# Router logits from the un-normed residual, routing during the next batch, and a slot table in DRAM filled by PoolE transfers

## What was changed

1. The router's logits are made from `xs` before it is normed: TensorE turns `xs` and multiplies with the router's weights; VectorE then multiplies by the scale `s2` and adds `shifted`, the column sums of the weights (`wsum`, two matmuls with ones at the start) times `n2`. The turning no longer waits for the normed rows.
2. The order on all three engines follows the pair number `g`; a batch is routed, chosen and placed in the course of the next one. The last batch's rows are all normed by ScalarE.
3. For batches 0 to 2 the one-hot tables and slot matmuls go. VectorE makes `place_at`, and PoolE writes each token's number into a table in DRAM (`slot_tokens`, cleared first) by indirect transfers, 16 a batch, each of 128 four-byte numbers. The sync queue reads the table back into `taken`. Batch 3 alone goes through the one-hot tables, and its result is added.

```diff
--- before.py
+++ after.py
@@ -41,6 +41,7 @@
 
 OUT_OF_RANGE = float(1 << 20)
 NO_SLOT = float(1 << 16)
+NO_PLACE = float(1 << 21)
 SPLITS = 3
 
 
@@ -162,6 +163,7 @@
     PAIRS = J // 2
 
     hn_rows = nc.dram_tensor("normed_rows", [T, D + EXTRA], F32).ap()
+    slot_tokens = nc.dram_tensor("slot_tokens", [E * CAP, 1], F32).ap()
     out_rows = out.rearrange("b s d -> (b s) d")
 
     ctx = ExitStack()
...
@@ -279,7 +280,10 @@
         slot = se("slot", [P, TOP_K * J], I32)
         digit = se("digit", [P, 2, TOP_K * J], I32)
         digit_f = se("digit_f", [P, 2, TOP_K * J])
-        token = se("token", [P, TOP_K * J])
+        place_at = se("place_at", [P, B - 1, TOP_K * J], I32)
+        token = se("token", [P, B, TOP_K * J])
+        wsum = se("wsum", [P, E])
+        shifted = se("shifted", [P, J, E])
         ed = se("ed", [P, B, J])
         extra = se("extra", [P, B, J, EXTRA])
         taken = se("taken", [P, E * YT])
@@ -315,7 +319,8 @@
         p_tot = ps[:, 2, 0:2 * E].rearrange("p (a e) -> p a e", a=2)
         p_slot = ps[:, 2, P:P + E * YT]
 
-        p_lg = [ps[:, 3 if b + 1 < B else 6, 0:J * E].rearrange("p (j e) -> p j e", j=J) for b in range(B)]
+        p_lg = ps[:, 3, 0:J * E].rearrange("p (j e) -> p j e", j=J)
+        p_ws = ps[:, 6, 0:E]
         p_t = [ps[:, 4 + i, :].rearrange("p (j k t) -> p j k t", j=2, k=KD) for i in range(2)]
         p_x = [ps[:, 6 + i, :].rearrange("p (j d) -> p j d", j=2) for i in range(2)]
         p_g = [ps[:, 2 * i, :] for i in range(2)]
...
@@ -409,6 +420,15 @@
         STEPS = KF * NC
         EARLY = 3
 
+        def turned_at(g):
+
+            first = PAIRS
+            if g < first:
+                return []
+            if g <= first + 2:
+                return [2 * (g - first), 2 * (g - first) + 1]
+            return [g - 1]
+
         def made_before(e, c):
 
             if c == 0:
@@ -458,6 +478,8 @@
 
             for n in range(NSTAGE):
                 load_piece(0, n, first=True)
+            sp.wait_ge(consts_ready, 2)
+            sp.dma_start(slot_tokens.rearrange("(p t) a -> p (t a)", p=P), none[:, :]).then_inc(tokens_empty, 16)
             for n in range(NSTAGE, NPIECE):
                 load_piece(0, n)
 
@@ -467,9 +489,7 @@
                   .then_inc(x1_stored, 16)
 
             def store_hn(b):
-                sp.wait_ge(xf_ready, J * (b + 1) if b + 1 < B else J * B - J // 2)
-                if b + 1 == B:
-                    sp.wait_ge(xf_rest_ready, J // 2)
+                sp.wait_ge(xf_ready, J * (b + 1))
                 dst = hn_rows[b * S:(b + 1) * S, 0:D]
                 sp.dma_start(dst.rearrange("(p j) d -> p j d", j=J), hn[:, b * J:(b + 1) * J, :])\
                   .then_inc(hn_stored, 16)
@@ -490,6 +510,8 @@
                 store_extra(b)
             sp.wait_ge(extra_ready, 2)
             store_extra(B - 1)
+            sp.wait_ge(tokens_written, 16 * (B - 1) * TOP_K * J)
+            sp.dma_start(taken[:, :], slot_tokens.rearrange("(p t) a -> p (t a)", p=P)).then_inc(tokens_in, 16)
             for n in range(NSTAGE, NPIECE):
                 load_piece(1, n)
             for e in range(2, E):
@@ -517,8 +539,9 @@
                               allow_small_or_imprecise_dtypes=True))
             ch.step(pool.iota(patch1[:, :], [[P, 2]], base=1, channel_multiplier=1,
                               allow_small_or_imprecise_dtypes=True))
-            ch.step(pool.iota(token[:, :], [[0, TOP_K], [1, J]], base=1, channel_multiplier=J,
-                              allow_small_or_imprecise_dtypes=True))
+            ch.step(pool.iota(token[:, :, :].rearrange("p b (k j) -> p b k j", k=TOP_K), [[S, B], [0, TOP_K], [1, J]],
+                              base=1, channel_multiplier=J, allow_small_or_imprecise_dtypes=True))
+            ch.step(pool.memset(none[:, :], 0.0))
             ch.step(pool.memset(extra[:, :, :, :], 0.0))
             ch.settle()
             ch.step(pool.affine_select(earlier[:, :, :], earlier[:, :, :], [[P, 2], [-1, 2 * P]], ALU.is_gt, 0.0,
@@ -612,6 +635,15 @@
                 if e < E:
                     for n in pieces:
                         split(e, n, e % 2, e >= 2)
+
+            pool.wait_ge(tokens_empty, 16)
+            for b in range(B - 1):
+                pool.wait_ge(place_ready, b + 1)
+                for i in range(TOP_K * J):
+                    pool.indirect_dma_start(
+                        slot_tokens, bass.IndirectOffsetOnAxis(ap=place_at[:, b, i:i + 1], axis=0),
+                        token[:, b, i:i + 1], None, bounds_check=E * CAP - 1, oob_is_err=False,
+                    ).then_inc(tokens_written, 16)
 
             pool.wait_ge(read_row_ready, 1)
             pool.wait_ge(hn_stored, 16 * 2 * B)
@@ -697,6 +729,7 @@
 
             def normalise2(b, m):
 
+                act.wait_ge(norm_ready, b + 1)
                 for j in (2 * m, 2 * m + 1):
                     act.activation(hn[:, b * J + j, :], xs[:, b * J + j, :], ACT.Identity,
                                    bias=n2[:, j:j + 1], scale=s2[:, j:j + 1]).then_inc(xf_ready, 1)
@@ -709,13 +742,11 @@
                 act.wait_ge(ft_done, PAIRS * b + m + 1)
                 act.activation(fT[:, m % 2, :, :, :], p_ft[m % 2], ACT.Copy).then_inc(fT_ready, 1)
 
-            def norm(r):
-                act.wait_ge(var_ready, r + 1)
+            def root2(b):
+                if b:
+                    act.wait_ge(xf_ready, J * b)
+                act.wait_ge(var_ready, b + 1)
                 act.activation(s2[:, :], v2[:, :], ACT.Sqrt).then_inc(std_ready, 1)
-                act.wait_ge(norm_ready, r + 1)
-                normalise2(r, 0)
-                normalise2(r, 1)
-
 
             root1(0)
             normalise1(0, range(0, 2))
@@ -733,26 +764,35 @@
                     copy_h(0, m)
                 normalise1(1, range(3 * (m - 2), min(3 * (m - 1), J)))
 
+            copy_h(1, 0)
+            copy_h(1, 1)
             for b in range(1, B):
-                copy_h(b, 0)
-                copy_h(b, 1)
-                norm(b - 1)
-                copy_h(b, 2)
-                normalise2(b - 1, 2)
-                normalise2(b - 1, 3)
-                copy_f(b - 1, 0)
-                copy_f(b - 1, 1)
-                if b + 1 < B:
-                    root1(b + 1)
-                copy_h(b, 3)
-                normalise1(b + 1, range(0, 4))
-                copy_f(b - 1, 2)
-                normalise1(b + 1, range(4, 6))
-                copy_f(b - 1, 3)
-                normalise1(b + 1, range(6, 8))
-            norm(B - 1)
+                for m in range(PAIRS):
+                    g = PAIRS * b + m
+                    if m == 0:
+                        root2(b - 1)
+                    if m == 1 and b + 1 < B:
+                        root1(b + 1)
+                    for q in turned_at(g):
+                        copy_f(q // PAIRS, q % PAIRS)
+                    if m == 2:
+                        normalise1(b + 1, range(2, 4))
+                    if g + 2 < PAIRS * B:
+                        copy_h((g + 2) // PAIRS, (g + 2) % PAIRS)
+                    if m == 0:
+                        normalise2(b - 1, 0)
+                        normalise2(b - 1, 1)
+                    elif m == 1:
+                        normalise2(b - 1, 2)
+                        normalise1(b + 1, range(0, 2))
+                    elif m == 2:
+                        normalise2(b - 1, 3)
+                    else:
+                        normalise1(b + 1, range(4, J))
+            copy_f(B - 1, PAIRS - 1)
+            root2(B - 1)
             for m in range(PAIRS):
-                copy_f(B - 1, m)
+                normalise2(B - 1, m)
 
             def high_rows(e, c, filled=LEAST):
                 n, x0 = turned(c, filled), first_column(c, filled)
@@ -835,6 +875,9 @@
                                diag[:, h * n:(h + 1) * n, :, :].rearrange("p b a q -> p (b a q)"),
                                start=True, stop=True)
             mm.then_inc(bc_done, 1)
+            for k in range(KD):
+                mm = pe.matmul(p_ws, ones[:, :], wr[:, k, :], start=(k == 0), stop=(k == KD - 1))
+            mm.then_inc(wsum_done, 1)
 
             def count(b):
 
@@ -861,19 +904,20 @@
                 pe.matmul(o[:, 1, :], powers[:, 1, :], u0, start=False, stop=False)
                 pe.matmul(o[:, 1, :], powers[0:NQB, 2, :], u1, start=False, stop=True).then_inc(dp_done, 1)
 
-            def turn(dst, done, ready, b, m):
-                if ready is xf_ready and b == B - 1 and m >= PAIRS // 2:
-                    pe.wait_ge(xf_rest_ready, 2 * (m - PAIRS // 2) + 2)
+            def turn(dst, src, done, ready, b, m):
+                if ready is x1_ready:
+                    pe.wait_ge(ready, PAIRS * b + m + 1)
                 else:
                     pe.wait_ge(ready, J * b + 2 * m + 2)
                 for i in range(2):
-                    src = hn[:, b * J + 2 * m + i, :]
```

(215 more changed lines are left out.)

## The program it belongs to

```python
x = x + xattn(layernorm(x), ctx, ...)          # embeds @ W_in^T + depooled context, one row per token
xf = layernorm(x).reshape(T, 256)              # T = 4096
logits = clip(xf @ Wr, -CLAMP, CLAMP)          # 8 experts
top_v, top_i = top_k(logits, 2)
top_p = softmax(top_v)
pos = running count of each expert over the tokens' two choices, in order
kept = pos < 1280                              # capacity of an expert
xe[expert, pos] = xf[token]                    # gather of each expert's rows
h = silu(xe @ W1) * (xe @ W3); ye = h @ W2
out[token] += top_p * kept * ye[expert, pos]
return x + out
```

## Where the time went without the edit

| | before |
|---|---|
| median of 3 runs | 797.72 us (793.87 to 798.49) |
| profiled execution | 790.32 us, span 788.6 us |
| PE, PEld busy | 90%, 82% |
| DVE, ACT, POOL busy | 54%, 32%, 54% |
| mean granted TensorE clock | 0.94 |
| read_row ready, first gather | 173.8 us, 174.05 us |
| first matmul of the experts | 180.77 us |

### One profiled run, no edit

One profiled execution on the slowest core, in us unless ns is written; L12 is line 12 of the kernel. 1 busy time (PEld: TensorE's weight loads), 2 busy tenths in 40 slices (PEclk: granted clock), 3 DMA queues, 4 the chain that ended last, 5 costly groups with the idle time before them and its releaser, 6 DMA issues.

```text
span 788.6 us, 12485 instructions
## 1 busy us (share of the span) xinstructions
PE 708.0 (90%) x4578; PEld 644.3 (82%) x4578; DVE 427.1 (54%) x922; ACT 251.5 (32%) x565; POOL 429.4 (54%) x366
## 2 busy tenths in 40 slices
PE   2897989718989999998999999999999999999994
PEld 1365878618879998898998899998988999879994
DVE  6869788653573447335544563446445543483441
ACT  3543644203323223223422333133233232322331
POOL 5515000017980589418876893388578916896612
PEclk9589979558999999999999999999999999999997
DMA  7501225203440133203431332044223312511300
GB/s 251 207 1 54 108 106 187 57 11 106 103 132 21 55 112 109 81 23 103 109 106 59 113 98 80 25 110 125 80 77 108 109 46 70 108 45 38 74 22 15
DMA packets 36404, 67.87 MB, mean 86 GB/s; under 512 B 11313, under 2 KB 23988, under 8 KB 35276
## 3 DMA queue, kind: packets, MB, share of 16 engines
q1 hardware_dynamic: 24780, 39.49, 15.9%
q0 software_dynamic: 11520, 27.12, 12.5%
HBM read 52.16 MB, written 18.94 MB: 90 GB/s over the span
## 4 chain that ended last, share of the span: by engine, by line
PE 74%; DVE 15%; issue 6%; ACT 2%; POOL 1%; DMA 1%; DVEq 0%; POOLq 0%; ACTq 0%
PE ps L996 21%; PE ps L998 20%; PE ps L997 20%; DVE act_l L1391 4%; PE ps L886 3%; PE ps L973 2%; DVE hm L1413 1%; PE ps L872 1%; PE ps L898 1%; PE ps L889 1%; ACT act_h L779 1%; ACT sg L788 1%; PE ps L909 1%; DVE st L1199 1%; DVE st L1151 1%
## 5 line engine op out<-in xcount | busy, mean ns | idle before, releaser
L788 ACT ACTIVATE sg<-ps 128x256 f32<-128x256 f32 (+3 forms) x184 | 87.0, 473 | 377.9 <-PE ps L998 377.9
L1413 DVE TENSOR_TENSOR hm<-sg,ps 128x256 f32<-128x256 f32 (+3 forms) x184 | 97.5, 531 | 183.8 <-ACT sg L788 170.6
L996 PE MATMUL ps<-xl_later,w_hi 128*128 128x512 f32 (+3 forms) x480 | 169.9, 354 | 4.6 <-DVE hm L1413 3.0
L607 POOL DMA_INDIRECT out_dram<-sums,write_row x80 | 81.0, 1013 | 161.5 <-DVE sums L1401 147.0
L997 PE MATMUL ps<-xh_later,w_hi 128*128 128x512 f32 (+3 forms) x480 | 168.7, 351 | 0.0
L998 PE MATMUL ps<-xh_later,w_lo 128*128 128x512 f32 (+3 forms) x480 | 168.5, 351 | 0.0
L996 PE MATMUL ps<-w_lo,act_h 128*128 128x256 f32 x528 | 151.5, 287 | 4.6 <-DVE act_l L1391 3.6
L997 PE MATMUL ps<-w_hi,act_h 128*128 128x256 f32 x528 | 148.9, 282 | 0.0
L998 PE MATMUL ps<-w_hi,act_l 128*128 128x256 f32 x528 | 148.8, 282 | 0.0
L586 POOL DMA_INDIRECT rows<-normed_rows,read_row x80 | 79.2, 990 | 123.1 <-DVE read_row L1347 99.0
L1391 DVE TENSOR_TENSOR act_l<-hm,act_h 128x256 fp32r<-128x256 f32 (+3 forms) x184 | 137.0, 746 | 12.5 <-ACT act_h L779 6.4
(11 more groups left out here) (197 smaller groups left out, 937.9 us busy)
## 6 DMA issues: line engine op xcount, KB each, us to landing
stage<-in_L_ffn_W_dram SPq DMA_DIRECT2D x48, 512.0 KB, 3.9
xs<-in_x_dram SPq DMA_DIRECT2D x4, 1024.0 KB, 11.7
out_dram<-xs SPq DMA_DIRECT2D x4, 1024.0 KB, 3.9
normed_rows<-hn SPq DMA_DIRECT2D x4, 1024.0 KB, 5.8
rows<-normed_rows,read_row POOLq DMA_INDIRECT x80, 3.3
sums<-out_dram,write_row POOLq DMA_INDIRECT x80, 3.1
out_dram<-sums,write_row POOLq DMA_INDIRECT x80
cx<-in_ctx_dram SPq DMA_DIRECT2D x1, 1024.0 KB
```

The source lines that it names most:

```text
L607: pool.indirect_dma_start(out_rows, bass.IndirectOffsetOnAxis(ap=write_row[:, place:place + 1], axis=0), sums[:, t, :], None, bounds_check ...
L788: act.activation(sg[f % 2][:, 0:n], p_g[f % 2][:, 0:n], ACT.Silu).then_inc(sg_ready, 1)
L996: pe.matmul(o, ah, bl, start=first, stop=False)
L1413: dve.tensor_tensor(hm[f % 2][:, 0:n], sg[f % 2][:, 0:n], p_u[f % 2][:, 0:n], ALU.mult)\
```

## Measured

New time over old: 0.9883, so faster.

The changed kernel takes 785.94 us (median of 4 runs, 785.28 to 788.69), the kernel before 796.94 us (4 runs): ratio 0.9883, 95% interval 0.9842 to 0.9923, so it is faster, by about 11 us. In a second comparison on one chip, 6 runs against 9, it was 785.95 against 794.23 us, ratio 0.9913 (0.9878 to 0.9947). The forecast was 778.5 us.

A forecast was written before the change was run, and what follows sets the result against it. The change acts on the first 174 us, bounded by when read_row is made; the TensorE-bound expert stage stays. Terms -18 - 5 + 5 = -18, about 20 with the shortened wait: 797.7 - 19 = 778.5 us, range 768 to 788.

The forecast's parts named there:

- The tail: End of routing: last batch's logits made from the raw residual, choice starts near 138 us, 19 us earlier; -18 us.
- The middle: Batches 0 and 1 lose one-hots and matmuls; scores and shift add about 1.5 us a batch; estimated -5 us.
- a shorter wait before the last residual: Before the last residual: a shortened wait brings the saving from 18 to about 20 us.
- The start: VectorE waits for the weight sums, so the bounds comparison begins near 18.7 instead of 13.45 us; +5 us.
- The transfers: 48 on idle PoolE at 0.99 us each, 16 us a batch; batch 2's end near 146, read back by 151 or 152.
- strongest way to lose: A 4-byte transfer costs 2 us; 48 end near 196, read_row near 202 us: 826 us; chance of slower 0.06.
- A rival that fell: VectorE slowed by PoolE during the transfers: 788 us, as with a late table; no chance of its own given.

## Afterwards

### Why the forecast had the direction right and the size wrong

**The main cause.** The kernel got faster because routing no longer waits: the logits of the last batch are read 25 us earlier (131.90 against 157.22 us), and the slot matmuls end 22.9 us earlier (150.34 against 173.25). It got faster by only 8 to 11 us because the 48 indirect transfers on PoolE end at 165.30 us and their table is summed at 168.37, which gives 18 of the 23 us back. With 32 transfers instead of 48, and batch 2 through one-hots and matmuls again, the choice of rows was ready at 155.6 instead of 168.1 us and the kernel took 776.47 instead of 785.95 us on the same chip. The four kernels timed beside the one before agree with that account to 3 us or better:

| | choice of rows, earlier than before | median, below before |
|---|---|---|
| changed kernel | 5.5 us | 8.3 us |
| no transfers | 8.8 us | 9.6 us |
| 32 transfers | 18.0 us | 17.8 us |
| 48 transfers, column sums awaited later | 8.7 us | 9.9 us |

**The tail: right.** The forecast was that the logits would be ready as soon as the last batch is normed, which saves 18 us between the last residual and the last slot matmul. Measured: 39.4 us before (133.87 to 173.25), 21.7 us after (128.69 to 150.34), 17.7 us less. But the choice of rows did not wait for those matmuls any more, so most of this saving did not reach the kernel's time.

**The middle: right in direction, too small.** The forecast was 5 us for the one-hots of batches 0 and 1, less the new scaling and shift, and up to 2 us more for a shorter wait before the last residual. The last residual came 5.2 us earlier in spite of a start 3.6 us later, so the middle gave 8.8 us. With the one-hots of all batches put back and no transfers, the last residual came 10.0 us later: 10.5 us of VectorE work was almost all on the path. The scaling and the shift added about 0.7 us of VectorE time a batch, not the 1.5 us of the forecast.

**The start: right in kind, too large.** 5 us were forecast for the wait for the column sums; the first depooling matmul came 3.6 us later, and 2.3 us in a second profile of the same kernel. The comparison queued behind the wait started 5.7 us later but took 1.42 us at its new place instead of 3.52. With that wait moved behind the wait for the bounds, 3.2 us came back in the first transfer and in the choice of rows.

**The transfers: the step that failed.** The forecast took 0.99 us for each, so 16 us for a batch's 16, let the last batch's 16 start when that batch is placed, near 130 us, and expected the table at 151 or 152 us, just hidden. Two sizes were wrong. The larger is the cost of one: it is 1.28 us as a rule and 1.31 in the mean, since 0.30 us pass between two; the kernel before shows that for its row gathers (79 waits, 24.1 us), outside the busy mean. The other is the spacing: the batches are placed 11.5 and 14.6 us apart, while 16 transfers take 21, so the queue grows, and it is 48 transfers from the first placement at 101.8 us on, not 16 from the last. The first starts at 102.7, and 48 x 1.31 = 63 us later, with the last pause off, stands the measured end, 165.3 us. An estimate of the two shares: 48 transfers at 0.99 us from 102.7 us on would end at 150.2 us, 4 us behind the forecast's 146; the pauses between transfers, and a few transfers that took longer, bring the other 15 us. The forecast did count one chain of 48 in its strongest way to lose, at 2 us each, but not in its sum; 2 us each did not occur.

The end of such a row is not the landing of the data: the sync queue, which waits for the landing, issued its read of the table 1.2 us after the last row's end (166.48 against 165.30 us). The Trainium skill, page "Perfetto Trace Analysis", section "DMA Instruction — SWDGE (GPSIMD)", says that such a row ends when the last descriptor has been generated, not when the data have been moved. This trace agrees as far as it goes: the wait for the landing lasted past the end of the row.

**A rival that fell.** The forecast also feared that PoolE's transfers slow VectorE. They hardly do: the 128x2048 comparison for `lane_hot` takes 2.28 us with them running, as before without them. Some small operations do take longer: `digit`, 0.17 us elsewhere, took 0.44 us at 112.40. An estimate from all VectorE rows between 101 and 146 us, each against the usual time of its kind, gives some 2 us in all, against 0.2 us in the kernel before and in the one without transfers.

**Luck.** The forecast had routing end 18 to 20 us earlier and the profile shows 4.9, yet the time was only 7.4 us above the forecast. The middle, which gave more than its 5 us, and the start, which cost less, made up for some of the 18 us of the transfers. A further 3 to 6 us of the measured gain is in no term of the forecast and not in the first pair of profiles. (The sum itself came to -18; 19 was taken off for half of the shorter wait, and 797.7 - 19 is 778.7, not 778.5 us.)

**What stays open.** In the first pair of profiles the experts start 5.1 us earlier after the change, and the medians differ by 8 to 11 us; the profiled execution before (790.32 us) was faster than every timed run of that kernel, and what took longer in those is not shown. The expert stage, unchanged, took 607.8 us in the profile before and 607.6 to 612.2 us in the five others. Part of that is TensorE's granted clock: in stretches of 20 us from the first expert matmul on, it was 1.00 in all but the first and the last stretch of the two shortest (607.6 and 607.8 us), while the longest (612.2 us, with 32 transfers) had two more at 0.91 and the changed kernel (611.1 us) three at 0.91, 0.95 and 0.97. What made it fall there is not shown.

### What to carry to other kernels

When work moves to an idle engine, price a queue, not an item: the pitch from start to start (busy plus the gap to the next) times all items since the first, against the spacing at which they arrive, and only the last batch's where the queue has emptied before. A split between two ways (here 32 transfers and two batches by matmuls) can beat either alone: 776.5 us against 786.0 and 784.6. A small new wait early in an in-order queue delays all that stands behind it; put it where its result is needed.

### What the runs showed of the hardware

VectorE operations on 8 elements a partition, 0.17 us elsewhere, took about 2 us when they started while PoolE worked on tensors. The timeline of both in the changed kernel:

```profile
69.07 2.36 POOL L578 TENSOR_TENSOR w_lo<-stage,w_hi 128x1024 fp32r<-128x1024 f32 x1
69.63 1.83 DVE L1179 TENSOR_TENSOR sum<-st 128x8 f32<-128x8 f32 x1
...
72.53 2.37 POOL L578 TENSOR_TENSOR w_lo<-stage,w_hi 128x1024 fp32r<-128x1024 f32 x1
72.71 2.21 DVE L1183 SCALAR_TENSOR_TENSOR dev<-gap,half_sq 128x8 f32<-128x8 f32 x1
```

Each ends within 0.03 us of PoolE's operation (71.43 and 71.46, 74.90 and 74.92 us), while the four `bn_stats` just before, with one input, which run until 69.6 us and so beside the first of PoolE's two, start 0.33 us apart as they do elsewhere. The norm of batch 0, from its first sum to `n`, takes 8.8 us this way before the change and 8.7 after, that of batch 3 1.7 us. The Trainium skill, page "SBUF — State Buffer", section "SBUF: two separate sides", says that VectorE and GpSimd share a port pair which one holds for a whole instruction while the other blocks, for VectorE operations with two inputs from SBUF too where the GpSimd operation reads SBUF; this trace agrees.
